# A graph layer and a mixture of experts on one core: the weight halves of the projection stage at other tiles

## The diff under test

At tile t, with k, q = divmod(t, 4), the pieces of weight work move. ScalarE squared the halves of weight k at q = 2 and q = 3; now the first half of weight k + 1 is squared at q = 3 (that of weight 0 at tile 1) and the second half of weight k at q = 2. TensorE's sum of the norm moves from q = 0 of the next four to q = 3 of this one, and VectorE's scale with it. The second low half moves from q = 3 to q = 2. The high halves stay at q = 0 and q = 1. `EARLY` is 3.

```diff
@@ ScalarE, loop over the tiles
                 act.activation(XH[:, t, 0:D], z_ps[t % 2][:, 0:D], ACT.Copy).then_inc(s_zh, 1)
+
                 k, q = divmod(t, 4)
+                if t == 1:
+                    weight_norm(0, 0)
+                if q == 2:
+                    weight_norm(k, 1)
+                if q == 3 and k < EARLY:
+                    weight_norm(k + 1, 0)
                 if q < 2 and k >= 1:
                     weight_high(k - 1, q)
-                if q >= 2:
-                    weight_norm(k, q - 2)
@@ VectorE, loop over the tiles
                 k, q = divmod(t, 4)
-                if k >= 1:
-                    if q == 0:
-                        weight_scale(k - 1)
-                    if q == 1:
-                        low_part(k - 1, 0)
-                    if q == 3:
-                        low_part(k - 1, 1)
+                if q == 3 and k < EARLY:
+                    weight_scale(k)
+                if q == 1 and k >= 1:
+                    low_part(k - 1, 0)
+                if q == 2 and k >= 1:
+                    low_part(k - 1, 1)
                 if t == 7:
                     mask(1, 0)
@@ TensorE, loop over the tiles
                     turn(t + 1)
                 project(t)
-                if t % 4 == 0 and t >= 4:
-                    weight_norm(t // 4 - 1)
+                if t % 4 == 3 and t // 4 < EARLY:
+                    weight_norm(t // 4)
                 if t == 6 or t == 10:
                     transpose_rows(1, t // 10)
```

## The computation

```python
x = x + gnn(layernorm(x), adj)     # x 2048 x 256, adj 2048 x 2048
x = x + ffn(layernorm(x))
# gnn: relu([h @ W_self + b_self, (mask @ h / deg) @ W_nb + b_nb] @ W_comb + b_comb), mask = adj > 0
# ffn: 8 experts, the best 2 of a token by softmax(x @ gate_w + gate_b), top_w their softmax
for e in range(8):
    ce = jnp.sum(jnp.where(top_i == e, top_w, 0.0), axis=-1)
    h = jax.nn.relu(x @ w1[e] + b1[e])            # 256 -> 1024
    out = out + ce[..., None] * (h @ w2[e] + b2[e])   # 1024 -> 256
```

## Where the time went without the edit

| what | value |
|---|---|
| median of 3 runs | 462.09 us (461.49 to 466.46) |
| profiled execution, its own time | 461.72 us |
| span of the profile | 459.9 us |
| busy TensorE matmul / VectorE / ScalarE | 359.8 / 287.4 / 222.7 us |
| VectorE, ScalarE busy between 58.7 and 68.1 us (9.40 us) | 6.30, 7.41 us |
| the same, TensorE matmul | 7.96 us, granted clock 1.00 |

### Profiler output for the unedited kernel

The page is one execution under the profiler, slowest core; times in us unless marked ns, Lnnn a source line. Parts: engine busy times, 40 slices in busy tenths (PEclk is TensorE's granted clock), DMA queues, the critical chain, the costliest instruction groups (busy, mean ns, idle before and its releaser), DMA issues.

```text
span 459.9 us, 13426 instructions
## 1 busy us (share of the span) xinstructions
PE 359.8 (78%) x4089; PEld 313.6 (68%) x4090; DVE 287.4 (62%) x759; ACT 222.7 (48%) x471; POOL 162.1 (35%) x203
## 2 busy tenths in 40 slices
PE   2716984989878766599375898999999999999980
PEld 1513552888767755488364788989898898989860
DVE  1594575899998978658354356555555555656550
ACT  2124868588865611164131355454545455555530
POOL 3211000265442785473711133332323232333341
PEclk9956999799997998799888899999999999999996
DMA  7999934766663462854641345444445445454510
GB/s 173 348 375 351 363 74 162 203 135 132 138 127 68 105 188 85 260 184 113 170 148 47 109 135 149 106 134 130 136 127 141 129 127 137 131 138 130 139 14 0
DMA packets 41100, 69.71 MB, mean 152 GB/s; under 512 B 5028, under 2 KB 30824, under 8 KB 40936
## 3 DMA queue, kind: packets, MB, share of 16 engines
q1 hardware_dynamic: 31608, 52.31, 33.3%
q0 software_dynamic: 9456, 16.94, 20.8%
HBM read 45.32 MB, written 12.77 MB: 126 GB/s over the span
## 4 chain that ended last, share of the span: by engine, by line
PE 41%; DVE 21%; DMA 15%; issue 9%; POOL 5%; ACT 3%; SPq 3%; DVEq 0%; POOLq 0%; ACTq 0%
DMA out_dram<-XL,dst_now 9%; PE bank L1310 6%; PE bank L1312 5%; PE bank L1311 5%; PE bank L1321 5%; PE bank L1322 5%; PE bank L1323 5%; DMA XH<-W1S 3%; DMA hrow<-in_x_dram 2%; DVE W1S L781 2%; POOL hslots L478 2%; DVE W2S L781 2%; DVE maskT L692 2%; PE bank L1296 2%; PE bank L1205 1%
## 5 line engine op out<-in xcount | busy, mean ns | idle before, releaser
L655 ACT ACTIVATE raw_last<-bank,biasA,scaleA 128x128 f32<-128x128 f32 x312 | 117.5, 457 | 130.5 <-PE bank L1312 130.5
L1310 PE MATMUL bank<-junk,XH 128*128 128x128 f16 x608 | 119.7, 221 | 20.6 <-DMA XH<-W1S 13.2
L1312 PE MATMUL bank<-junk,W1S 128*128 128x128 f16 x624 | 123.2, 223 | 0.0
L520 POOL DMA_INDIRECT out_dram<-XL,dst_now x39 | 65.9, 1689 | 162.6 <-DMA out_dram<-XL,dst_now 86.0
L1311 PE MATMUL bank<-junk,XH 128*128 128x128 f16 x608 | 119.6, 221 | 0.0
L1321 PE MATMUL bank<-W2S,hrow 128*128 x312 | 86.1, 276 | 7.0 <-DVE hrow L1081 7.0
L1079 DVE CAST hrow<-raw_last 128x512 f16<-128x512 f32 x78 | 33.9, 434 | 87.6 <-ACT raw_last L655 85.0
L1322 PE MATMUL bank<-W2S,hrow 128*128 x312 | 86.2, 276 | 0.0
L1323 PE MATMUL bank<-W2S,hrow 128*128 x312 | 86.0, 276 | 0.0
L1310 PEld LDWEIGHTS bank<-junk,XH 128*128 128x128 f16 x608 | 60.2, 99 | 28.5 <-DMA XH<-W1S 14.4
L1148 PE MATMUL bank<-XH,maskT 128*128 128x257 f16 x256 | 63.4, 287 | 1.7 <-DVE maskT L692 1.1
(11 more groups left out here) (215 smaller groups left out, 626.0 us busy)
## 6 DMA issues: line engine op xcount, KB each, us to landing
XH<-W1S SPq DMA_DIRECT2D x38, 512.0 KB, 3.3
adj_rows<-in_adj_dram POOLq DMA_DIRECT2D x16, 512.0 KB, 5.3
W2S<-in_L_ffn_w_dram SPq DMA_DIRECT2D x8, 1024.0 KB, 13.4
W1S<-in_L_ffn_w_dram SPq DMA_DIRECT2D x7, 1024.0 KB, 12.1
maskT<-hslots SPq DMA_DIRECT2D x39, 132.5 KB, 2.1
hrow<-in_x_dram SPq DMA_DIRECT2D x4, 512.0 KB, 10.7
x<-in_x_dram SPq DMA_DIRECT2D x16, 128.0 KB, 2.6
out_dram<-x SPq DMA_DIRECT2D x16, 128.0 KB, 1.7
```

The source lines that it names most:

```text
L520: pool.indirect_dma_start(out=out, out_offset=AT(ap=dst_now[:, u:u + 1], axis=0), in_=yg[:, u], in_offset=None, bounds_check=N - 1, oob_is ...
L655: ins = act.activation(act32[:, c], src, ACT.Relu, scale=scaleA[:, bass.ds(e, 1)], bias=biasA[:, bass.ds(e, 1), c:c + 1].rearrange("p a c ...
L1310: pe.matmul(dst, hi, xgT[:, u, kd], start=(kd == 0), stop=False)
L1312: ins = pe.matmul(dst, lo, xgT[:, u, kd], start=False, stop=(kd == KD - 1))
```

## On the chip

The kernel now needs 0.77% less time.

| | before | changed |
|---|---|---|
| median of 9 runs each | 462.48 us (461.27 to 466.46) | 459.78 us (457.55 to 461.41) |
| ratio of the times, 95% interval | | 0.9923 (0.9894 to 0.9953) |
| profiled execution, its own time | 461.72 us | 461.41 us |
| span of the profile | 459.9 us | 459.7 us |
| TensorE, ScalarE, VectorE busy | 359.8, 222.7, 287.4 us | 361.5, 222.5, 287.4 us |

The changed kernel is 0.8% faster: 2.7 us by the medians, 2.2 to 4.9 us by the interval. Its profiled execution happens to be the slowest of its nine, so the two spans say little of the gain; the stages say more.

What follows compares the result with a forecast made beforehand. The prediction took ScalarE and TensorE together to pace the projection tiles, broken by stalls for the scale. Minus 4.83, plus 0.3, plus 0.4 gave minus 4.1 us: 462.09 - 4.1 = 458.0 us, between 456.0 and 460.8.

Steps and rivals of the forecast that it cites:

- The stalls: Projection stage: ScalarE's three waits for w_scale, 1.13, 1.85 and 1.85 us, all go, minus 4.83 us.
- The costs against it: Projection stage: plus 0.3 us for the first Square and plus 0.4 us for TensorE having almost no slack, both estimates.
- the first Square: Projection stage, tile 1: ScalarE's Square stands ahead of the copy that tile 3's projection needs, plus 0.3 us.
- the missing slack: Projection stage: TensorE at 1.74 against 1.78 us, so its norms and mask transposes show, plus 0.4 us.
- the work behind keeps the lead: After the projection stage: a serial chain on VectorE, ScalarE and TensorE starts 4.1 us sooner and keeps it.
- The rival: Projection stage: Squares ahead of copies delay projections, TensorE waits, the clock drops in the gaps; 463.5 us, no own chance given.

Runs made afterwards that it cites:

- the second profile: The changed kernel run again with no edit and profiled a second time: 458.64 us, ratio 0.9900 against the kernel before.

## Afterwards

### Why the prediction was right, and where a step missed

**The main cause of the gain is the wait for the scale.** Before the change ScalarE stood three times in the projection stage, for 1.13, 1.85 and 1.85 us, until VectorE had made a weight's scale, because the scale was made at the very tile whose high half needs it. With the scale one tile earlier no such wait is left in the tile loop, the stage takes 28.50 us instead of 32.44 us, and the kernel 459.78 us instead of 462.48 us. With the second low half moved alone the three waits stayed, at 1.13 to 1.14 us each; with that low half put back alone, and the rest of the change kept, none for the scale returned, and 2.5 of the 3.3 us gained between the first and the third high half stayed. The Trainium skill, in "Perfetto Trace Analysis", section "Optimization Strategy", advises to find the gaps of the engine that matters and make what they wait for start sooner; this trace agrees: 4.83 us of such gaps went, and the stage ended 3.9 us earlier.

**The stalls: right.** The prediction counted all three as gone, minus 4.83 us, and they were.

**The costs against it: right together, one mis-sized.** The prediction gave 0.3 us to the first Square, which now stands ahead of a copy that TensorE needs, and 0.4 us to norms and mask transposes that show once TensorE has no slack. The change acts behind the second tile's copy of z. From there to the fourth tile's copy the stage takes 3.57 us instead of 3.32 us, so the Square cost 0.25 us. From the fourth tile's copy to the first high half it takes 2.38 us instead of 3.31 us, 0.93 us less where the stall alone was worth 1.13 us; from the first to the third high half it became 3.32 us shorter where two stalls made 3.70 us. So the missing slack cost 0.20 and 0.38 us, together 0.58 us, not 0.4. It shows as waits of ScalarE for TensorE, 0.16 to 0.19 us before five copies of z in this stretch, where the kernel before had one, of 0.15 us. The sum for the stage was minus 4.1 us in the prediction and minus 4.0 us in the trace; the end of the stage lay 3.93 us earlier in both profiles of the changed kernel.

**That the work behind keeps the lead: right on the whole, but not stage by stage.** The prediction let the lead of the changed kernel over the kernel before run through unchanged to the end, and the forecast of 458.0 us rests on that. Measured were 459.78 us in the first series of runs and 458.64 us in the second, 2.7 and 4.0 us below the kernel before. The predicted 4.1 us lie within the interval of the first series, 2.2 to 4.9 us. When the stage was held back by 4.3 us, by four added copies ahead of it, the time rose by 4.1 to 5.3 us, so on the whole a shift of this stage arrives at the end. But the lead was 5.7 us at the start of the expert stage, for the most part because TensorE's full clock came back sooner after a long wait (about 3 us of work at half clock instead of 5.8 us), and fell to 3.6 us between expert tiles 4 and 6, where it came back later (nearly 5 us instead of 3 us after one wait, 5.1 us instead of 4.1 us after the next). In the first profile the turns of the expert loop then took another 2.6 us (a lead of 4.2 us at tile 12, 1.6 us at the last); in the second profile of the same kernel the turns were short and 3.8 us arrived. So the step that missed is that the work behind keeps the lead: it won up to 1.9 us and lost 1.8 to 1.9 us again, and in one execution lost 2.6 us more. That the first two nearly cancel was not foreseen and was, as far as the runs show, luck.

TensorE's clock shows in the rows as granted 0.50 after a wait and 1.00 some time later, with about 3 to 6 us of work at half clock in the stretches told here. The Trainium skill, in "TensorE: Matmul & The Clock Gate", section "What's actually happening", says that half rate is the state at rest, that activity lifts it, and that how many matmuls of one kernel run slow varies from run to run; the rows here agree with the first two, and with the third in that two executions of the changed kernel, both resuming at 76.7 us, were granted 0.54 and 0.50 from 78 to 80 us and 1.00 and 0.93 from 80 to 81 us. The kernel of the same schedule, only held back by 4 us, spent 1.7 to 1.8 us less between expert tiles 4 and 6 than the changed kernel, and worked 6.1 us at half clock in the aggregation stage, so that it had neither the gain nor the loss. Whether these follow from when the stage begins or from chance stays open: both profiles of the changed kernel and that of the kernel with the low half put back had the loss, the other three had not.

**The rival: not met.** It had the Squares delay each projection and the clock drop in the gaps, to 463.5 us. One such gap came, 0.26 us at tile 3, and the granted clock stayed 1.00 from 44 to 70 us.

### What to carry to other kernels

When one engine waits for a tiny result of another, look at which round of the loop makes it: a result of three instructions of 0.15 us cost up to 1.85 us a time because it was made in the round that used it, and two times of three behind a 1.28 us piece of work of the round before, which could stand a round earlier. Then follow the lead through the later stages at a few fixed points before explaining the total: here the changed kernel was 3.9 us ahead at the end of the stage in each of two profiles, while its lead at the last expert tile was 1.6 us in one and 3.8 us in the other.

### What the runs showed of the hardware

- TensorE's idle time at a turn of the expert loop, in which it waits for nothing that the profile shows, differs between executions of one kernel: in the changed kernel 1.03 to 1.14 us in all six turns of one execution, and in another 1.11 and 1.20 us in the first two and 1.54 to 1.76 us in the last four. What makes it longer was not tried. The Trainium skill, in "Advanced Engine Details and Errata", section "Control Flow Timing", gives about 108 ns for a compare and branch; by that alone a turn would cost an estimated 0.1 us, and the measured gaps are more than nine times the 108 ns, so most of a turn is something else.
- After a wait of TensorE the half clock lasted from about 3 us of work (from 76.7 us in the changed kernel) to 5.8 us (from 80.5 us in the kernel before) and 6.1 us (from 81.0 us in the changed kernel held back by 4.3 us). Stretches of the trace with such differences moved the lead by up to 1.9 us, half of what the stage gained.
